# The next pair's scores ahead of the even turn in a stream of attention pairs

## What was changed

In `PairAttention.pe` the scores of pair s+1 are issued right behind the values of pair s-3, ahead of `between(s, 1)` and of the even turn. In the local layers' work on VectorE the second sum of squares and the start of the norm (`norms_in`) go from part 0 to part 2 of their step, that is from ahead of the copy of the odd turned unit and the inversion to behind them.

```diff
@@ PairAttention.pe
             if self.has(s - self.LAG):
                 before_values(s - self.LAG)
                 self.pe_values(nc, pe, s - self.LAG)
+            if self.has(s + 1):
+                before_scores(s + 1)
+                self.pe_scores(nc, pe, s + 1)
             between(s, 1)
             if self.has(s - 1):
                 self.pe_turn(nc, pe, 2 * s - 2)
-            if self.has(s + 1):
-                before_scores(s + 1)
-                self.pe_scores(nc, pe, s + 1)
             between(s, 2)
@@ LocalLayers.dve, between
-                               (-3, 0, lambda i: sum_squares(i, 0)), (-3, 0, lambda i: sum_squares(i, 1)), (-3, 0, norms_in),
+                               (-3, 0, lambda i: sum_squares(i, 0)), (-3, 2, lambda i: sum_squares(i, 1)), (-3, 2, norms_in),
```

## What the kernel has to compute

```python
# first cross attention: 4 batches x 16 heads, 256 queries x 256 keys, masked
# local attention: 2 layers x 4 sequences x 8 heads; per head:
q, k = l2norm(q) * qs, l2norm(k) * ksc
q, k = rotary_xpos(q, k)
sim = einsum('bhwid,bhwjd->bhwij', q * 8.0, [k of the window before, k])
o = softmax(where(mask, -max, sim)) @ v
x = x + o @ wo
h = layer_norm(shift_token(x)) @ w1 + b1
x = x + (a * gelu(g)) @ w2 + b2              # a, g = halves of h
# second cross attention: 4 batches x 16 heads, 256 queries x 512 keys
```

## Where the time went without the edit

| what | value |
|---|---|
| median of 3 runs | 1136.26 us (1134.66 to 1136.46) |
| the profiled execution's own time | 1132.63 us |
| its span | 1130.9 us |
| TensorE busy (matmul) | 973.8 us, 86% |
| VectorE busy | 704.2 us, 62% |
| ScalarE busy | 603.1 us, 53% |
| GpSimd busy | 313.2 us, 28% |
| idle before the turns (L199 matmuls), whole span | 20.4 us, of it 19.1 released by VectorE's copy L262 |
| idle before the scores (L187 matmuls), whole span | 6.6 us, of it 6.5 released by VectorE's masking L287 |

### Profiler output for the unedited kernel

One profiled execution on the slowest core, in us unless ns is written; L12 is line 12 of the kernel. 1 busy time (PEld: TensorE's weight loads), 2 busy tenths in 40 slices (PEclk: granted clock), 3 DMA queues, 4 the chain that ended last, 5 costly groups with the idle time before them and its releaser, 6 DMA issues. The chain is left out here.

```text
span 1130.9 us, 20371 instructions
## 1 busy us (share of the span) xinstructions
PE 973.8 (86%) x6680; PEld 700.2 (62%) x6680; DVE 704.2 (62%) x2653; ACT 603.1 (53%) x1612; POOL 313.2 (28%) x454
## 2 busy tenths in 40 slices
PE   4999997678788879999999999979999865694698
PEld 2777774445555556677777777756777644383368
DVE  3565556667777686666656655546656597886641
ACT  2877775556766567566666665543333214462322
POOL 0434335455554442222222233320000110000080
PEclk9999998989999899999999999998999997887799
DMA  8200000000000000000004200000000130000000
GB/s 282 98 2 1 2 1 1 19 1 2 1 1 1 1 2 1 1 2 1 1 1 161 81 2 2 1 2 1 1 1 1 39 128 1 1 1 22 0 1 20
DMA packets 15040, 25.16 MB, mean 22 GB/s; under 512 B 2220, under 2 KB 12503, under 8 KB 14168
## 3 DMA queue, kind: packets, MB, share of 16 engines
q1 hardware_dynamic: 14936, 23.86, 5.9%
HBM read 23.33 MB, written 0.52 MB: 21 GB/s over the span
## 5 line engine op out<-in xcount | busy, mean ns | idle before, releaser
L307 POOL TENSOR_SCALAR arena<-arena,recip 128x256 f32<-128x256 f32 (+3 forms) x384 | 199.2, 532 | 440.9 <-DVE recip L270 440.8
L242 ACT ACTIVATE arena<-arena,negmax 128x256 f32<-128x256 f32 (+3 forms) x384 | 208.5, 544 | 94.4 <-DVE negmax L287 93.9
L199 PE MATMUL ps<-ident,arena 128*128 128x128 f32 x960 | 155.8, 283 | 20.4 <-DVE arena L262 19.1
L199 PEld LDWEIGHTS ps<-ident,arena 128*128 128x128 f32 x960 | 109.5, 143 | 79.3 <-issue 68.5
L287 DVE CUSTOM_DVE_ANT_0 arena<-ps,kmask_all 128x512 f32<-128x512 f32 x128 | 88.0, 691 | 100.2 <-PE ps L187 98.6
L187 PE MATMUL ps<-arena 64*128 64x256 f32 (+2 forms) x768 | 98.8, 376 | 6.6 <-DVE negmax L287 6.5
L211 PE MATMUL ps<-arena 128*64 128x128 f32 (+1 forms) x1280 | 99.9, 295 | 0.0
L262 ACT COPY arena<-ps 128x512 f32<-128x512 f32 (+1 forms) x128 | 71.5, 559 | 49.1 <-PE ps L199 46.3
L211 PEld LDWEIGHTS ps<-arena 128*64 128x64 f32 x1280 | 71.0, 138 | 41.0 <-issue 32.1
L287 DVE CUSTOM_DVE_ANT_0 arena<-ps,mask 128x256 f32<-128x256 f32 x128 | 48.9, 422 | 69.1 <-PE ps L187 45.7
L262 DVE COPY arena<-ps 128x512 f32<-128x512 f32 (+1 forms) x128 | 83.5, 652 | 2.8 <-PE ps L199 2.7
(11 more groups left out here) (328 smaller groups left out, 1828.7 us busy)
## 6 DMA issues: line engine op xcount, KB each, us to landing
experts<-in_fc SPq DMA_DIRECT2D x1, 2304.0 KB, 9.6
experts<-in_proj SPq DMA_DIRECT2D x1, 2304.0 KB, 14.0
experts<-in_inter SPq DMA_DIRECT2D x1, 2048.0 KB, 10.8
experts<-in_output SPq DMA_DIRECT2D x1, 2048.0 KB, 15.2
arena<-in_L_ffn_wqkv SPq DMA_DIRECT2D x2, 768.0 KB
rows<-in_rows SPq DMA_DIRECT2D x1, 1090.0 KB, 6.1
arena<-in_L_xattn_Wkv SPq DMA_DIRECT2D x1, 1024.0 KB, 8.3
arena<-in_L_ffn_w SPq DMA_DIRECT2D x2, 341.0 KB
```

Of the source, the lines that this page charges most:

```text
L199: last = nc.tensor.transpose(net.ps[:, self.turn_bank + u % 2, dst:dst + P], net.probs[:, u % 4, src:src + P], net.ident[:])
L242: nc.scalar.activation(x, x, ACT.Exp, bias=net.negmax[:, u % 4, i:i + 1], scale=-1.0, accum_out=net.sums[:, u % 4, i:i + 1]).then_inc(self ...
L307: nc.gpsimd.tensor_scalar(x, x, net.recip[:, u % 4, i:i + 1], 1.0, ALU.mult, ALU.mult).then_inc(self.normed, 1)
```

## Forecast, written ahead of the run

TensorE was taken to set the pace in the second cross attention, mutual engine waits in the local layers. 1136.3 plus 6 x 0.4 = 2.4 gave 1138.7; predicted 1138.5 us, 8 times in 10 between 1130 and 1146.

## Measured

The kernel now needs 1.1% more time.

The changed kernel takes 1146.45 us (6 runs, 1144.01 to 1148.45), the kernel before on the same chip 1134.89 us (6 runs). The ratio is 1.0109, with a 95% interval of 1.0084 to 1.0134: slower by about 12 us. The span of the profiled execution went from 1130.9 to 1143.5 us, TensorE's busy time hardly changed (973.8 and 974.7 us), so the time went into waits.

A forecast was written before the change was run, and what follows sets the result against it.

The forecast's parts named there:

- The zero put down for the second cross attention: Second cross attention: TensorE sets the pace, scores wait 0.0 us, two groups only swap order; nothing put down.
- the zero for the slots without an MLP: Local layers, the two slots without an MLP: taken as even, no change in time.
- The zero for the first cross attention: First cross attention: nothing put down for this stage.
- The gain from the moved sums: Local layers: VectorE's copy (0.55 us) comes before sums and norm; gate's product and MLP output start about 0.4 us earlier.
- The slots with an MLP: Local layers, six slots: even turn and key turns slip 0.4 us behind the moved scores, 2.4 us slower in all.
- The rival way: Local layers: waiting for VectorE's copy limits the slot; about 1 us a slot gained, 8 us, 1128 us; chance of faster 0.30.

## Afterwards

### Why the prediction was right about the direction and wrong about the size

The forecast was 1138.5 us, slower by 2.2 (its sum gives 2.4), with a range up to 1146; measured were 1146.45 us against 1134.89, slower by 11.6.

**The main cause.** The new order costs about 25 us in two stages, and the rest of the change gives back about 14. In the second cross attention it delays the even turn until behind the scores; ScalarE copies that turn before it copies q, and TensorE's next keys' projection waits for q's copy (27 waits and 7.8 us more than before). With q's copy moved ahead of the turn's on ScalarE and nothing else, the kernel took 1132.95 us instead of 1146.45; with the old order put back in this stage alone 1134.75 us. In the local layers scores that wait for VectorE's masking now stand ahead of projections that wait for nothing, and ahead of the even turn that ScalarE's copy of v waits behind: with the old order put back there alone the kernel took 1133.33 us, 13.1 us less; with only the projections put back ahead of the scores, 1141.89 us.

The parts, each from a run against its neighbour:

| part | us |
|---|---|
| second sum and start of the norm moved, alone | -9.0 (1135.5 to 1126.45); -7.3 in the traces |
| new order in the local layers | +13.1 (1133.33 without it) |
| new order in the second cross attention | +11.7 (1134.75 without it) |
| new order in the first cross attention | -4.8, the remainder; alone -3.5, not settled |

The remainder is 1146.45 - 1135.5 = 11.0, less 13.1 and 11.7, plus 9.0; with 7.3 in place of 9.0 it is -3.1. The first part was measured on the kernel before, the next two on the changed one, so the remainder also holds whatever they do to each other.

**The zero put down for the second cross attention failed; with the zero for the slots without an MLP it is what cost most.** The prediction took TensorE as the limit there, since its scores waited 0.0 us, and a swap of two groups as free. The argument was right in what it said: the masking waits for the turn, which now stands behind the scores, and its start did not move earlier (3.3 us behind the start of the values' product before, 3.4 after, and 2.8 and 2.9 in the next step). It looked at VectorE alone. The even turn is also waited for by ScalarE, whose queue carries the copies of q and k behind the copy of the turn. A zero wait on TensorE showed that TensorE was the limit, not how much slack the others had. The timeline of the kernel before had it:

```profile
661.29 1.13 PE L187 MATMUL ps<-arena 64*128 64x256 f32 x8
661.40 0.58 ACT L262 COPY arena<-ps 128x512 f32<-128x512 f32 x1 [0.79 <-PE ps L199]
661.88 0.38 ACT L1027 COPY arena<-ps 128x256 f32<-128x256 f32 x1
...
662.36 0.66 PE L199 MATMUL ps<-ident,arena 128*128 128x128 f32 x4
...
663.07 1.02 PE L960 MATMUL ps<-kv_in,arena 128*128 128x512 f32 x2
```

ScalarE copied the even turn (L262) and then q (L1027), until 662.26 us, just while TensorE made the scores (L187). The keys' projection (L960) started 0.81 us after q's copy had ended. The change takes the scores from between them, 1.07 us, so about 0.26 us had to be missing; 0.29 us a time were measured, 27 times.

**The zero for the first cross attention failed too, in the other direction.** Its step fell from 5.06 to 4.86 us with no wait involved; from 38 to 165 us that is 25 steps and 5 us, most of the lead of 5.6 us at the stage's end.

**The gain from the moved sums was under-sized.** Put at 0.4 us in each of six slots, it was 9.0 us in all by the medians and 7.3 us in the traces: 0.53 us in a slot at full granted clock, that is 1.00 (31.03 to 30.5), 3.0 us in the very first one, where the wait before the odd turn fell from 5.92 to 2.90 us, and about 1.5 in the next (29.2 to 27.7 us). The 1.7 us between the two figures stay open; the runs are four, with granted clocks of 0.941 to 0.95.

**The slots with an MLP behaved as described only at full clock.** The hidden projection was put 1.7 us later and came 1.7 later; the MLP output was put 0.4 us earlier and came 0.5 earlier; projection of v, even turn and key turns were put 0.4 us later and came 0.2 later. Three of the five such slots that lie between two key turns had a granted clock of 1.00 and took 31.2 us each, against 31.03 before and 30.5 with the sums moved alone: there the order costs 0.7 us and the sums give back 0.5. The other two took 33.7 us at a granted clock of 0.90. All five take 160.9 us, and 155.4 with the old local order.

**Taking the two slots without an MLP as even failed.** Measured from key turns to key turns, the two slots without an MLP took 59.6 us in the changed kernel and 52.5 with the old local order, 7.1 of the 13.1 us (granted clock 0.80 and 0.87). In the old order TensorE makes the values' projection while VectorE finishes the norm; in the new one the projection stands behind scores that wait up to 4.31 us for the masking. The forecast gave no reason for taking them as even, and overlooked that scores, once moved, wait for the masking ahead of work that waits for nothing.

**The rival way** was a kernel faster by 8 us because VectorE's copy was the slot's limit. Its mechanism is real: it is what the moved sums give when nothing else is changed, 1126.45 us. The new order of TensorE took it away again.

### What to carry to other kernels

When a group moves ahead in an in-order queue, price it for everything that now stands behind it, and for every reader of what it delays, in each stage the helper serves. A group with a wait belongs behind work that has none; and a short copy that frees a bank should not queue behind a long wait on another engine. Time the parts of a change separately: here a part worth 7 to 9 us was hidden in a change that lost 12.

### What the runs showed of the hardware

**TensorE saves a gap when the half-array groups stand together.** Scores use half the rows (64*128) and values half the columns (128*64), the rest the full array (128*128). One step of the first cross attention, weight loads of the kernel before:

```profile
99.45 0.63 PEld L211 LDWEIGHTS ps<-arena,experts 128*64 128x64 f32 x8
...
100.47 0.42 PEld L199 LDWEIGHTS ps<-ident,arena 128*128 128x128 f32 x4 [0.39 <-issue]
...
101.05 0.73 PEld L187 LDWEIGHTS ps<-experts 64*128 64x128 f32 x8 [0.17 <-issue]
...
102.12 0.30 PEld L393 LDWEIGHTS ps<-arena 128*128 128x128 f32 x2 [0.33 <-issue]
```

And of the changed kernel:

```profile
101.54 0.63 PEld L211 LDWEIGHTS ps<-arena,experts 128*64 128x64 f32 x8
...
102.56 0.73 PEld L187 LDWEIGHTS ps<-experts 64*128 64x128 f32 x8 [0.38 <-issue]
...
103.62 0.42 PEld L199 LDWEIGHTS ps<-ident,arena 128*128 128x128 f32 x4 [0.33 <-POOL arena L307]
```

The gaps sum to 0.89 us a step before and 0.71 after, which is 0.18 of the 0.20 us that the step lost. The group behind the even turn has none now. The Trainium skill, page TensorEngine Tiling (Array Packing), section Key Properties, says that a change of tiling mode drains TensorE. The traces agree in kind: fewer changes between full and half-array groups, fewer gaps; that the drain is the cause was not isolated.

**A small VectorE instruction can last as long as a GpSimd one.** In the changed kernel a 128x2 `tensor_scalar` (L330) took 1.92 us, from 205.53 to 207.45 us, and GpSimd's addition L756 ran from 205.07 to 207.42; the norm's 128x32 one (L796) took 1.29 us next to such an addition (299.82 to 301.11; GpSimd to 301.07), and 0.18 us without one at 208.61. The Trainium skill, page SBUF — State Buffer, section Who interferes with whom, says that VectorE and GpSimd contend for one shared pair of ports under an exclusive lock. Both ends agree with that within 0.04 us. In every slot with an MLP of the kernel before, of the changed one and of the one with only the sums moved, the norm's instruction ends within 0.1 us of the end of GpSimd's addition, after lasting between 0.32 and 1.82 us: its end did not move with the sums.

**The granted clock was lower where TensorE waited more, but was not settled as a cause.** In the stretch from 210 to 240 us it was 0.78 in the changed kernel and 0.87 with the old local order, and single groups ran at the lower of the clock's two levels (in the changed kernel the projection L591 at 322.59 took 3.51 us instead of 1.99, with a granted clock of 0.50 from 323 to 325 us; TensorE had waited 1.28 us just before it). The three slots with an MLP at full clock put the order's own price at 0.7 us each. How much of the rest of the local 13.1 us is clock rather than order could not be taken apart by these runs.
